# Who issues the fold of the softmax row sums: ScalarE behind its copy, or SyncE

**Profile.** How to read it: one execution, slowest core, us unless ns; L and a number is a source line. 1 busy time by engine, 2 the same in 40 slices (tenths; PEclk the granted TensorE clock), 3 DMA queues, 4 the chain that set the end, 5 groups by cost and what they waited for, 6 DMA issues and landing times.

```text
span 609.9 us, 16281 instructions
## 1 busy us (share of the span) xinstructions
PE 553.1 (91%) x6392; PEld 430.7 (71%) x6392; DVE 418.1 (69%) x830; ACT 448.0 (73%) x750; POOL 388.1 (64%) x610
## 2 busy tenths in 40 slices
PE   8798878898889989899999989899889989999996
PEld 5467756666767767677767767677667778877785
DVE  5577866794776777686876786868766684465443
ACT  2627674899778787978699787978697799946642
POOL 4279356777869387396587677667839858835330
PEclk9899997999999999999999999999999999999999
DMA  8535427232433041424623044424323232101111
GB/s 287 182 84 136 108 70 184 54 108 56 109 93 107 21 127 54 114 67 97 171 62 92 15 121 117 110 59 107 93 54 94 81 103 75 56 20 45 44 45 34
DMA packets 46362, 55.71 MB, mean 91 GB/s; under 512 B 11643, under 2 KB 33469, under 8 KB 46286
## 3 DMA queue, kind: packets, MB, share of 16 engines
q1 hardware_dynamic: 44454, 53.81, 32.6%
q10 hardware_dynamic: 1832, 0.87, 0.5%
HBM read 22.31 MB, written 4.49 MB: 44 GB/s over the span
## 4 chain that ended last, share of the span: by engine, by line
PE 59%; DVE 17%; ACT 12%; POOL 5%; issue 4%; DMA 2%; ACTq 0%; SPq 0%; DVEq 0%; POOLq 0%
DVE nmax L1847 6%; PE rest L361 5%; PE rest L486 4%; PE quad L398 4%; PE rest L447 4%; PE rest L474 4%; PE rest L449 4%; PE rest L448 4%; PE rest L498 4%; PE quad L342 4%; ACT p L1145 3%; PE quad L307 3%; ACT rest L1196 2%; PE rest L430 2%; DVE quad L1844 2%
## 5 line engine op out<-in xcount | busy, mean ns | idle before, releaser
L2582 POOL TENSOR_SCALAR_AFFINE_SELECT p<-p 128x448 f32<-128x448 f32 x64 | 41.3, 646 | 76.2 <-ACT p L1145 51.5
L1847 DVE TENSOR_REDUCE nmax<-quad 128x8 f32<-128x1032 f32 x64 | 78.9, 1234 | 2.2
L430 PE MATMUL rest<-bt_hi,w_hi 128*128 128x256 f16 x256 | 70.2, 274 | 5.6 <-DVE hid_lo L1908 4.1
L1196 ACT ACTIVATE rest<-rest,bias,scale_g 128x256 f32<-128x256 f32 x128 | 63.2, 536 | 13.2 <-PE rest L432 12.6
L447 PE MATMUL rest<-w_hi,hid_hi 128*128 128x256 f16 x256 | 69.9, 273 | 1.3 <-DVE hid_lo L1908 1.2
L1145 ACT ACTIVATE p<-quad,scale_s 128x768 f32<-128x768 f32 (+1 forms) x72 | 58.4, 823 | 17.0 <-PE quad L342 16.2
L432 PE MATMUL rest<-bt_hi,w_lo 128*128 128x256 f16 x256 | 69.8, 273 | 0.0
L431 PE MATMUL rest<-bt_lo,w_hi 128*128 128x256 f16 x256 | 69.8, 273 | 0.0
L449 PE MATMUL rest<-w_hi,hid_lo 128*128 128x256 f16 x256 | 69.8, 273 | 0.0
L448 PE MATMUL rest<-w_lo,hid_hi 128*128 128x256 f16 x256 | 69.8, 272 | 0.0
L1908 DVE SCALAR_TENSOR_TENSOR hid_lo<-rest,inv_f,hid_hi 128x512 f16<-128x512 f32 x64 | 46.4, 742 | 31.2 <-ACT hid_hi L1206 30.9
(11 more groups left out here) (239 smaller groups left out, 1538.9 us busy)
## 6 DMA issues: line engine op xcount, KB each, us to landing
k_st<-k_two SPq DMA_DIRECT2D x64, 128.0 KB, 2.5
v_blk<-vn SPq DMA_DIRECT2D x16, 512.0 KB, 5.9
q_st<-q_two SPq DMA_DIRECT2D x64, 64.0 KB, 2.1
k_st<-k_two SPq DMA_DIRECT2D x64, 64.0 KB, 2.0
rb<-den_rows SPq DMA_DIRECT2D x16, 256.0 KB
x<-x SPq DMA_DIRECT2D x16, 256.0 KB, 2.8
out<-x SPq DMA_DIRECT2D x16, 256.0 KB, 2.2
xa<-x SPq DMA_DIRECT2D x7, 512.0 KB, 4.7
```

The source lines that it names most:

```text
L430: e.matmul(dst, w1_hi[:, k, ms], bt_hi[:, k, :], start=(k == 0), stop=False)
L1196: e.activation(dst, dst, ACT.Gelu_apprx_tanh, bias=bias_1[:, m:m + 1], scale=scale_g[:, 0:1]).then_inc(s_gl, 1)
L1847: e.tensor_reduce(nmax[:, :, :, qt].rearrange("p a j -> p j a"), quad[:, :, 2 * QB - 2:2 * WIN].rearrange("p j (c a) -> p j a c", a=2), AX ...
```

**Timings so far.**

- time, median of 3 runs: 614.84 us (610.33 to 618.76)
- profiled execution, time: 611.74 us
- its span: 609.9 us
- granted TensorE clock, mean: 0.987 of full speed
- PE busy: 553.1 us (91%)
- PE weight loads busy: 430.7 us (71%)
- DVE busy: 418.1 us (69%)
- ACT busy: 448.0 us (73%)
- POOL busy: 388.1 us (64%)
- chain that ended last: PE 59%, DVE 17%, ACT 12%, POOL 5%, issue 4%, DMA 2%

**Reference program.**

```python
h = _layernorm(x) * (1 + ca) + sa
x = x + ga * attn_block(h)
h = _layernorm(x) * (1 + cb) + sb
x = x + gb * mix_block(h)

def attn_block(x):
    h = layer_norm(x, ln1_w, ln1_b)
    q, k, v = (heads(h @ W + b) for W, b in ((Wq, bq), (Wk, bk), (Wv, bv)))
    attn = softmax(einsum('blhd,bmhd->bhlm', q, k) * scale + bias)   # bias masks all but the window
    ctx = einsum('bhlm,bmhd->blhd', attn, v).reshape(B, L, D)
    x = x + ctx @ Wo + bo
    return x + gelu(layer_norm(x, ln2_w, ln2_b) @ W1 + b1) @ W2 + b2

def mix_block(x):                      # x_prev is x shifted by one token
    xr, xk = mu_r * x + (1 - mu_r) * x_prev, mu_k * x + (1 - mu_k) * x_prev
    return sigmoid(xr @ W_r.T) * (square(relu(xk @ W_k.T)) @ W_v.T)
```

**Modification.** The call that issues the fold leaves SyncE's list, where it stood 16 times, and becomes the end of `copy_den` on ScalarE, which first waits for its own copy and for the landing of the second transfer of the unit before. The order of all other calls is kept.

```diff
@@ copy_den(u), ScalarE @@
                 hold(e, s_rc, DMA * u)
                 e.activation(dn[:, :], ring_s.at["den", u][:, :], ACT.Copy).then_inc(s_dc, 1)
+                e.wait_ge(s_dc, u + 1)
+                hold(e, s_rs, DMA * u)
+                e.dma_start(rc[:, :], dn[0:P:HD, :]).then_inc(s_rc, DMA)
@@ SyncE @@
-            def fold_den(u):
-                if not 0 <= u < NU:
-                    return
-                e.wait_ge(s_dc, u + 1)
-                hold(e, s_rs, DMA * u)
-                e.dma_start(rc[:, :], dn[0:P:HD, :]).then_inc(s_rc, DMA)
@@ SyncE's list @@
             stacks(2, 0, 2)
-            fold_den(0)
             save_den(0)
             load_mod_g(0)
             spread_den(0)
             stacks(2, 2, 4)
-            fold_den(1)
             load_v(1)
             save_den(1)
...
             load_mod_a(3)
-            fold_den(2)
             stacks(3, 2, 4)
             load_residual(0)
             stacks(4, 0, 2)
             save_den(2)
...
```

More of the change, by code:

```diff
@@ L3130, in _ @@
             stacks(4, 2, 4)
-            fold_den(3)
             save_den(3)
@@ L3136, in _ @@
             load_x(4)
-            fold_den(4)
             stacks(5, 2, 4)
@@ L3147, in _ @@
             load_residual(2)
-            fold_den(5)
             save_den(5)
@@ L3157, in _ @@
             stacks(7, 2, 4)
-            fold_den(6)
             stacks(8, 0, 2)
@@ L3165, in _ @@
             load_mod_g(2)
-            fold_den(7)
             save_den(7)
@@ L3175, in _ @@
             load_residual(5)
-            fold_den(8)
             load_mod_g(3)
@@ L3183, in _ @@
             load_mod_a(6)
-            fold_den(9)
             save_den(9)
@@ L3194, in _ @@
             load_mod_o(3)
-            fold_den(10)
             save_den(10)
@@ L3202, in _ @@
             stacks(12, 2, 4)
-            fold_den(11)
             load_mod_g(4)
@@ L3212, in _ @@
             load_residual(9)
-            fold_den(12)
             stacks(13, 2, 4)
@@ L3219, in _ @@
             spread_den(12)
-            fold_den(13)
             save_den(13)
@@ L3231, in _ @@
             load_mod_o(5)
-            fold_den(14)
             save_den(14)
@@ L3236, in _ @@
             load_residual(12)
-            fold_den(15)
             save_den(15)
```

**After the run.** The edit cost 1.3% of the run time.

The changed kernel took 621.41 us (median of 4 runs, 620.57 to 622.30); the kernel before, with one more run on the same chip, 615.34 us (610.33 to 618.76). The ratio is 1.0131, with a 95% interval of 1.0086 to 1.0176: slower by 1.3%, 8.1 us by the ratio and 6.1 us by the medians. The profiled execution took 621.61 us, with a span of 619.9 us.

The account below looks back on a forecast made before the run. The prediction took TensorE, busy 91% of the span, to bound the kernel; 7 us of ScalarE pauses less 1.5 us from SyncE gave about 5.5 us over 614.84 us, so 620.0 us, range 613.0 to 627.0 us.

Parts of the forecast that it names:

- The main cause: On ScalarE behind each copy: it must see its copy ended, issue the fold and start again, 13.6 us over 16 units.
- The estimate of 0.85 us a pause: ScalarE, each of 16 units: exponentials start an estimated 0.85 us later, 13.6 us in all, not all reaching the end.
- 0.1 us of lost overlap: Before the change, ScalarE's exponentials start 0.1 us before the copy has ended; waiting for the copy gives that up.
- What is passed on: Of each unit's 0.85 us pause on ScalarE, 0.4 to 0.5 us was taken to reach the end, 7 us in all.
- The two idle times that the prediction read ahead of time: ScalarE soon idles after the copy, 0.28 us in one unit read and 1.38 us in another, absorbing part of the pause.
- the credit for SyncE: SyncE gets back 16 issues of 0.66 us and unblocked stack loads: 1 to 2 us at most, 1.5 us taken off.
- it could not land sooner: The fold's landing was to gain nothing, since SyncE mostly stood ready for the copy already.
- the prediction's 7 us for the pauses: Sum over the units of the 0.4 to 0.5 us a unit passed on from ScalarE's pauses, before SyncE's 1.5 us.

**Why the prediction was right.**

The prediction was 620.0 us with a range of 613.0 to 627.0 us; 621.41 us were measured, 1.3% over the kernel before, with 0.9% forecast. The kernel slows because ScalarE stands still for 0.88 us in each unit, and in about half of the units TensorE then waits for a score bank that ScalarE frees too late. Point by point:

- **The main cause**, as forecast, is ScalarE's pause. It can start the exponentials only 1.38 us after the start of its copy instead of 0.50 us, since it waits for its own copy and then issues for 0.65 us. TensorE's wait for the banks that the exponentials free grew from 3.0 us to 7.4 us between the copies of units 3 and 15, 4.4 of the 4.89 us lost there. With the pause hidden, that is with the fold issued one call later and as many transfers on ScalarE, the 4.89 us lost between the copies of units 3 and 15 fell to 0.05 us and TensorE's wait to 2.9 us. With a second transfer in each pause they became 11.54 us and 11.5 us. The estimate of 0.85 us a pause met 0.88 us.
- **Which part of the pause.** The prediction counted 0.1 us of lost overlap, 0.66 us of issue and 0.1 us to start again. Adding the wait alone to the kernel before moved the next activation by 0.13 us and cost 0.32 us between the two copies. The issue, which stands exposed behind the wait, is the rest. The Trainium skill, "Perfetto Trace Analysis", section "Sequencer Loop", says that a sequencer pushes engine instructions into a queue, while it starts control instructions itself, in microcode. With the issue of a transfer read as such a control instruction, the traces agree: an issue placed behind a running activation of 0.90 us ran beside it (248.10 against 247.96 us), and one that stood directly behind the wait for the copy held up the next activation.
- **What is passed on.** The prediction took 0.4 to 0.5 us from each unit. From unit 3 to unit 14 it was 4.89 us over 12 units, 0.41 us on average, but no unit was average: behind units 6, 8, 10 and 12 the whole pause was lost (0.85 to 0.91 us), behind units 3, 4, 7, 9 and 13 at most 0.08 us. The two idle times that the prediction read ahead of time tell the cases apart: behind unit 5, where ScalarE soon idled 0.28 us, 0.70 us were passed on; behind unit 9, where it idled 1.38 us, none, and that wait shrank to 0.43 us. With the fold on ScalarE in units 3, 4, 7, 9, 13 and 15 alone the kernel took 611.15 us beside 611.53 us, ratio 1.0011 (0.9979 to 1.0044). That 0.41 us lies in the range of 0.4 to 0.5 us is in part luck: the prediction took an average from two idle times and did not count the units of either kind. Idle time did not always help, either: behind unit 8 a wait of 0.52 us stayed as long as it was, and behind unit 11 a wait of 0.87 us was used up and 0.35 us were passed on all the same.
- **The step that missed is the credit for SyncE**, 1.5 us in the sum. Between the two copies it was zero. With SyncE's waits put back at all 16 places, ScalarE still issuing, the kernel lost 4.87 us between the two copies, against 4.89 us without them. The 106.2 us at the fold moved on to the wait for the reciprocal, 30.6 us before and 133.2 us after. The Trainium skill, "DMA: Bandwidth & Descriptors", section "Issuing engines are not separate DMA queues", says that issuing from several engines saves only the sequencer's time to initiate a transfer. This trace agrees: from the start of the first fold to that of its reciprocal it took 2.1 us with either issuer, so all that moved was SyncE's 0.66 us a transfer, and SyncE's time was worth nothing here.
- **The fold brought nothing by going out sooner.** The prediction said that it could not land sooner, as SyncE mostly stood ready for the copy. In 14 of 16 units that holds: both kernels issue it 0.61 to 0.65 us after the start of the copy. Behind unit 6 it went out 5.95 us sooner, and VectorE used it no sooner for that (11.40 us after the copy before, 12.25 us after). The fold of unit 1 landed later, since the freed value loads went out 0.58 us ahead of it and VectorE waited 3.60 us. Putting these loads behind the second transfer removed that wait and brought no time back (ratio 1.0174, 1.0125 to 1.0224).

The sum closes only once the clock is allowed for. From the copy of unit 2 on, at a granted clock of 1.00, the profiled executions show 5.77 us of loss. Ahead of it lie two more pauses, at most 1.8 us, which makes up to 7.5 us, against 8.1 us by the ratio, 6.1 us by the medians and an estimated 7.9 us at equal mean clock (28 runs of the kernel before lie on a line of 4.0 us for each 0.01 of clock, with a scatter of 1.0 us). Held against this, the prediction's 7 us for the pauses were near, and its credit of 1.5 us for SyncE is most of what was missing. How much the first two pauses passed on stays open, because the clock in the first 117 us differs between executions; so does whether the change itself lowers that clock, as the variants with ScalarE's fold in all units had mean clocks of 0.975 to 0.982 beside 0.983 and 0.988 of the kernel before.

**What to carry to other kernels.**

A transfer that an engine issues behind its own result is not a free issue: that engine stands still for the end of the result and the whole issue. Before moving an issue, look for each place at how long the engine idles soon after. Here the pause of 0.88 us was free behind units 7, 9 and 13, where waits of 1.38 us and more followed, and lost whole behind units 6, 8, 10 and 12, where none of more than 0.52 us did; in between (0.87 us behind unit 11) a part of it was lost. If the issue must move, put it one independent call later so that it runs beside an activation (the loss between the copies fell from 4.89 to 0.05 us), but not behind a call that itself waits (there 1.5 us were lost at the end); and count nothing for the engine that is relieved unless somebody waits for its transfers.

**What was not expected of the hardware.**

TensorE's granted clock moves this kernel's time more than many a change. From 149 to 604 us it was 1.00 in all eight traces; what it lost lay ahead of that and, to a small part, in the last microseconds. The kernel before, unchanged, took 606.88 us with a mean granted clock of 0.998 and 615.54 us with 0.979. In the execution profiled after, the clock was at 1.2 GHz for a part of 48 to 54 us (granted 0.72), where TensorE had been busy 7.90 of the 8 us before (40 to 48 us); in the one profiled before it was at 2.4 GHz throughout that stretch, after 7.89 us of 8. Comparing two traces from a point behind that head, as from the copy of unit 3, gave numbers that repeated within 0.1 us (4.87, 4.89 and 4.96 us) where the medians of whole runs were several microseconds apart.
